# Two slices of w1 converted by GpSimd in the first batch instead of by ScalarE in the first step

## The diff under test

ScalarE no longer converts slices 6 and 7. GpSimd converts them, after its powers for the first norm of batch 0 and before those for the second norm, with one tensor_scalar each (multiply and add by the same two columns). Layer 2's wait for these two slices is on a semaphore of GpSimd's.

```diff
@@ semaphores
+        w1_pool = sem("w1_pool")
@@ gpsimd
             pool.wait_ge(first_var, NT + 1)
             nc.gpsimd.tensor_tensor(rs1[:, 0], var1[:, 0], neg_half[:], ALU.pow).then_inc(first_rs, 1)
+            pool.wait_ge(aff_set, 2)
+            pool.wait_ge(ld_k[1], 16)
+            for k in range(NH - 2, NH):
+                nc.gpsimd.tensor_scalar(w1[:, k], k1_raw[:, k], w1_aff[:, 0:1], w1_aff[:, 1:2],
+                                        ALU.mult, ALU.add).then_inc(w1_pool, 1)
             for k, t in enumerate(FIRST_TILES):
                 pool.wait_ge(first_var2, k + 1)
@@ scalar, first_step
                 gray_first(2, 0)
                 h0_high(0, 1)
-                w1_convert(6, 7)
                 h0_high(0, 2)
                 h0_high(0, 3)
-                w1_convert(7, NH)
                 edge_first(2, 0, 0, edge_init.sem, edge[0])
@@ tensor, layer2
                             if q == 0 and m == 0:
-                                pe.wait_ge(w_ready[1], k + 1)
+                                if k < NH - 2:
+                                    pe.wait_ge(w_ready[1], k + 1)
+                                else:
+                                    pe.wait_ge(w1_pool, k + 3 - NH)
```

## The program it belongs to

```python
def ref(x, txt, ...):
    h = edges(x)                                    # 8 images, 256 x 256, Scharr filter
    h = concatenate([h, txt], axis=1)               # 8 x 333 tokens x 256
    h = h + mixer(layernorm(h), ...)                # gated token mixer with a scan
    return h + ffn(layernorm(h), k0, k1, k2, s0, s1, s2)

def ffn(x, k0, k1, k2, s0, s1, s2):
    dense = lambda k, v: v @ where(k, 1.0, -1.0)    # k1 is boolean, 1024 x 1024
    h = s0 * dense(k0, concatenate([x, -x], -1))
    h = s1 * dense(k1, relu(h) * 2)
    return s2 * dense(k2, relu(h) * 2)
```

## Where the time went without the edit

| | |
|---|---|
| median of 3 runs | 336.60 us (336.27 to 336.61) |
| profiled execution: time, span | 336.12 us, 334.1 us |
| busy: PE (TensorE) | 329.1 us, 99% of the span |
| busy: DVE (VectorE) | 251.6 us, 75% |
| busy: ACT (ScalarE) | 172.3 us, 52% |
| busy: POOL (GpSimd) | 30.0 us, 9% |
| chain that ended last | PE 93%, DVE 2%, DMA 2%, ACT 1%, POOL 0% |
| granted TensorE clock | 0.999 |

### Its profile

How to read it: one execution, slowest core, us unless ns; L and a number is a source line. 1 busy time by engine, 2 the same in 40 slices (tenths; PEclk the granted TensorE clock), 3 DMA queues, 4 the chain that set the end, 5 groups by cost and what they waited for, 6 DMA issues and landing times.

```text
span 334.1 us, 6262 instructions
## 1 busy us (share of the span) xinstructions
PE 329.1 (99%) x2342; PEld 231.7 (69%) x2342; DVE 251.6 (75%) x555; ACT 172.3 (52%) x312; POOL 30.0 (9%) x49
## 2 busy tenths in 40 slices
PE   8999999999999999999999999999999999999996
PEld 7856675786577766687577865787566865777665
DVE  5887989879987799688996799697996766426122
ACT  4597957376525762356624664358614645234110
POOL 5301200110010100110001100101001100100000
PEclk9999999999999999999999999999999999999999
DMA  7950040002300131002300122001200000001001
GB/s 213 318 138 0 10 150 0 11 33 74 96 9 0 45 112 57 0 2 90 108 9 0 41 69 98 0 0 42 65 9 2 32 11 0 2 0 43 0 2 41
DMA packets 15660, 16.15 MB, mean 48 GB/s; under 512 B 2375, under 2 KB 13859, under 8 KB 15639
## 3 DMA queue, kind: packets, MB, share of 16 engines
q1 hardware_dynamic: 15257, 15.52, 15.0%
q10 hardware_dynamic: 382, 0.34, 0.3%
HBM read 9.96 MB, written 2.73 MB: 38 GB/s over the span
## 4 chain that ended last, share of the span: by engine, by line
PE 93%; DVE 2%; DMA 2%; SPq 1%; ACT 1%; issue 0%; POOL 0%; ACTq 0%; DVEq 0%
PE psQ L1332 25%; PE psQ L1333 24%; PE psQ L1391 7%; PE psB L1250 5%; PE psA L1250 5%; PE psB L1325 4%; PE psQ L1341 3%; PE psA L1210 3%; PE psB L1259 2%; PE psQ L1402 2%; PE psA L1315 2%; PE psA L1325 2%; DMA img<-in_x_dram 2%; PE psB L1263 1%; PE psB L1333 1%; PE psB L1332 1%
## 5 line engine op out<-in xcount | busy, mean ns | idle before, releaser
L1332 PE MATMUL psQ<-r0h,w 128*128 128x333 f16 x512 | 145.8, 304 | 0.1
L1333 PE MATMUL psQ<-r0l,w 128*128 128x333 f16 x512 | 145.7, 304 | 0.0
L765 DVE SCALAR_TENSOR_TENSOR edge<-gray,taps,edge 128x512 f32<-128x512 f32 x96 | 67.1, 746 | 1.5 <-ACT edge L478 1.3
L553 ACT ACTIVATE r<-psQ 128x666 f16<-128x666 f32 x32 | 23.2, 725 | 87.0 <-PE psQ L1333 87.0
L1332 PEld LDWEIGHTS psQ<-r0h,w 128*128 128x128 f16 x512 | 49.5, 97 | 26.3 <-issue 3.7
L1333 PEld LDWEIGHTS psQ<-r0l,w 128*128 128x128 f16 x512 | 49.5, 97 | 23.2
L979 DVE SCALAR_TENSOR_TENSOR r<-psQ,r 128x666 f16<-128x666 f32 x32 | 27.3, 852 | 38.1 <-ACT r L553 37.4
L979 DVE SCALAR_TENSOR_TENSOR r0l<-psQ,r0h 128x666 f16<-128x666 f32 x24 | 20.4, 851 | 8.7 <-ACT r0h L553 8.7
L1391 PE MATMUL psQ<-w,r 128*128 128x256 f16 x224 | 26.7, 273 | 0.0
L445 POOL TENSOR_TENSOR rs<-var,neg_half 128x3 f32<-128x3 f32 x7 | 8.6, 1234 | 176.3 <-DVE var L953 176.3
L1391 PEld LDWEIGHTS psQ<-w,r 128*128 128x128 f16 x224 | 21.7, 98 | 2.9
(11 more groups left out here) (179 smaller groups left out, 499.3 us busy)
## 6 DMA issues: line engine op xcount, KB each, us to landing
img<-in_x_dram SPq DMA_DIRECT2D x7, 768.0 KB, 4.8
gray<-gray SPq DMA_DIRECT2D x12, 225.8 KB
out_dram<-outb SPq DMA_DIRECT2D x7, 256.0 KB
k_raw<-in_L_ffn_k_dram SPq DMA_DIRECT2D x1, 1024.0 KB, 6.3
w_in<-in_w_pack_dram SPq DMA_DIRECT2D x1, 704.0 KB, 7.8
h<-in_txt_dram SPq DMA_DIRECT2D x8, 77.0 KB
out_dram<-outb SPq DMA_DIRECT2D x7, 77.0 KB
img<-in_x_dram SPq DMA_DIRECT2D x4, 128.0 KB, 2.9
```

The source lines that it names most:

```text
L553: act_fn(dst[:, 2 * q:2 * q + 2, 0:S], src[:, :, 0:S], ACT.Relu).then_inc(done.sem, 1)
L765: V.scalar_tensor_tensor(edge[c][:], gray[:, par, dy, :, dx:dx + D], taps[:, tap:tap + 1], edge[c][:], ALU.mult, ALU.add).then_inc(edge_ac ...
L1332: mm(dst, lhs, high[:, k, 0:S], start=first, stop=False)
L1333: return mm(dst, lhs, low[:, k, 0:S], start=False, stop=last)
```

## Expected

The prediction took TensorE, busy for 99% of the span, to bound the kernel. Its sum was 336.6 - 0.0 (ScalarE relieved) + 0.0 (GpSimd's new work), giving 336.5 us, range 336.1 to 337.1.

## On the chip

The kernel needs nearly the same time, 0.37% more.

The changed kernel takes 337.63 us (median of 6 runs, 337.26 to 337.99); the kernel before, timed beside it, takes 336.44 us (6 runs, 336.09 to 336.84). The ratio is 1.0037, with a 95% interval of 1.0027 to 1.0047: slower by 0.9 to 1.6 us.

A forecast was written before the change was run, and what follows sets the result against it.

The forecast's parts named there:

- TensorE bounds the kernel, and a change pays only through its waits: Whole kernel: TensorE is busy 99% of the span, so this change pays only if it shortens a TensorE wait.
- The two conversions taken from ScalarE bring nothing: First feed-forward layer's evictions: dropping two 1.23 us activations gains 0 us, 0.3 us at most, since VectorE sets r0l.
- GpSimd has room: GpSimd before its second-norm powers: idle 13.41 us, two slices need 2 to 6 us, TensorE needs them near 42 us.
- The new work costs nothing: Two slices added on GpSimd ahead of its second-norm powers: the new wait was put at 0.0 us.
- The prediction's sum: Whole kernel: 336.6 - 0.0 + 0.0, so 336.5 to 336.6 us.
- a rival on this path: Conversions delay VectorE's first mixing taps and w0 parts, TensorE's first projections start late: 337.6 us; slower by over 0.2%: 0.13.
- VectorE's slack: Delay VectorE can take before TensorE's first projections start late; the rival assumed 1 us beyond it.

## Afterwards

### Why the prediction was wrong

**The main cause.** The kernel went from 336.44 to 337.63 us. GpSimd's first conversion (1.19 us) held up a tiny VectorE operation, `rs1p` (one added to 128x3 elements), which took 1.03 us instead of 0.16. It stands on VectorE ahead of the first quarter of `w0` (weights of the first layer, made from bytes) and of the first mixing taps (the multiply-adds that make `mixT`, the input of TensorE's first projection), and that projection starts 0.15 us after the second tap in both traces. So the 0.87 us went straight into TensorE, whose first projection moved by 0.87 us against the work before it (0.74 us of that is recorded as a wait for the tap), and which never gets them back: from that work to the end of the span it is 318.9 us instead of 318.1. Shown by removal, and for the length of `rs1p` by dose: with GpSimd's conversions begun only after the first quarter of `w0`, `rs1p` took 0.16 us again and the kernel 336.34 us (ratio 1.0005, 0.9996 to 1.0015); with each conversion cut in two, `rs1p` took 0.60 us and the kernel 336.77 us (1.0009, 1.0000 to 1.0019); with the conversions only added, and ScalarE left as it was, the kernel took 337.34 us (1.0025, 1.0015 to 1.0035).

**TensorE bounds the kernel, and a change pays only through its waits.** Right, and it holds for losses too: of 2.86 us of new GpSimd work and 0.87 us of waiting on VectorE, it was the 0.87 us ahead of a TensorE start that counted.

**The two conversions taken from ScalarE bring nothing.** Right. TensorE's gap of about 0.3 us before it uses the third pair of `r0l`, the low halves of the first layer's output, stayed (0.41 us from start to start against 0.44 before), although ScalarE's eviction became 0.6 us earlier against its surroundings: VectorE's own order sets that pair. The kernel with GpSimd's conversions moved out of the way also has ScalarE relieved, and it is no faster than before.

**GpSimd has room: 1 to 3 us per slice in 13.41 us of idle time.** Right in size: 1.19 us for an undisturbed slice, 2.86 us for both as placed, and 11.42 us still idle. The slices were ready at 19.56 us, and TensorE nowhere waited for them.

**The new work costs nothing: this is the step that failed.** The prediction's sum asked only whether GpSimd was free and whether the slices came in time, and set the cost to 0.0 us. It did not ask what VectorE does in the same microseconds. The trace before had both halves of the answer: `rs1p` and the first quarter of `w0` run from 16.48 us, just as GpSimd comes free at 16.33, and the first projection follows the second tap by 0.15 us, the same distance as where TensorE does wait for VectorE, so there is no slack. The prediction named a rival on this path: VectorE late, the first projections late, 337.6 us. It gave 0.13 to everything slower by over 0.2%, and did not read "VectorE's slack", which was nearly zero. The rival also had the wrong operations: it let the mixing taps and the parts of `w0` wait, and these kept their length, while the tiny `rs1p` ahead of them waited. Its 1 us was an assumption. That its 337.6 us met the measured 337.63 is partly luck, as the wait came to 0.87 us and the rest is not explained by it.

**What the hold-up is.** The Trainium skill, "SBUF — State Buffer", section "Who interferes with whom", says that VectorE and GpSimd share one pair of SBUF ports as an exclusive lock held for a whole instruction. It counts among the operations that contend for it tensor_scalar in a two-port mode and, against a GpSimd instruction that reads SBUF as these conversions do, a VectorE operation with two SBUF inputs, but not one with at most one SBUF input outside those modes. The runs agree with it in the main. `rs1p` as a tensor_scalar waited (1.03 us); no run shows which mode it ran in. With `rs1p` written as a form with two SBUF inputs it waited as well (1.01 us, and the kernel took 337.42 us). The mixing taps, with one input in PSUM, took 0.56 us as always beside GpSimd. `rs1p` ended together with GpSimd's instruction (17.91 and 17.89 us), and its wait shrank with the length of that instruction. One two-input operation, `nmr` (128x3 elements), began 0.10 us after the conversion's recorded start and was not held up. And GpSimd's second conversion, started beside a two-input operation of VectorE, took 1.68 us instead of 1.19. By that rule, up to one whole GpSimd instruction could have been priced before the run, since the first quarter of `w0`, next behind `rs1p`, has two SBUF inputs.

**What stays open.** The wait accounts for 0.87 us, 0.26%. The full change measured 0.37% with an interval from 0.27%; the kernel with the conversions only added measured 0.25% and the one with the two-input `rs1p` 0.34%, both with intervals that hold 0.26%. In the profiled executions 0.36 us came from a later opening, before GpSimd's conversions began, and such openings varied by 0.57 us over six traces. Whether any part of that belongs to the change was not settled. The kernel whose conversions begin only after the first quarter of `w0` has the same opening code and the same order on ScalarE, and its interval (0.9996 to 1.0015) leaves at most 0.15% for both.

### What to carry to other kernels

Work moved to an idle GpSimd is not free because GpSimd is idle: list VectorE's operations in the same window, mark those with two inputs in SBUF and those like `rs1p`, a tensor_scalar from SBUF to SBUF (here 1.01 and 1.03 us instead of 0.16), and charge a wait on the critical path at up to the length of the GpSimd instruction that runs (here 0.87 us for one of 1.19 us). Put such work beside VectorE operations that take one of their two inputs from PSUM (the taps kept their 0.56 us), or cut it into shorter instructions; waiting for one earlier semaphore was enough here to bring the time back to that before. And read the slack of a hand-over from its other side: a consumer that starts a fixed 0.15 us after its producer in an unhindered trace has none when other hand-overs where the consumer does wait show the same distance.

### What the runs showed of the hardware

- An operation of 128x3 elements can take 1.03 us, over six times its usual 0.16 us. The wait appears as the operation's own busy time, not as idle time before it, so the waits view names only TensorE's 0.74 us for the tap and nothing on VectorE.
- GpSimd's conversion of 128x1024 bytes to float16 takes 1.19 us and half of it 0.76 us, so cutting it in two costs about 0.33 us per slice. ScalarE takes 1.23 us for the whole slice.
- In the kernel after, `nmr`, with two SBUF inputs, began 0.10 us after the recorded start of GpSimd's conversion and was not held up (0.16 us), and the three other kernels with a conversion there show the same at 0.10 to 0.11 us. `rs1p`, 0.18 to 0.19 us after that start, was held up. At the other end, an operation that overlapped the recorded conversion by its last 0.50 us grew by 0.28 us only. So the hold does not cover the whole recorded span of the GpSimd instruction; why was not tried.
